# Decay heads: the half without the diagonal first, and the diagonal block transposed as two 64-row tiles

## The edit

The half (bank) that has no diagonal block is computed first in every slot, so that the one with the diagonal is always the second. The diagonal block is then transposed as two tiles of 64 rows by 128 columns, each giving 64 columns of the bank: first the tile in the half of the array that `shifted` of this slot uses, then the one in the other half. Between the two, TensorE waits on a new semaphore (`near_mm`) that the first of them increments. Both stand at the end of the slot, whichever half the diagonal is in.

```diff
-    def use_of(i, half):
+    def use_of(i, turn):
         turns = min((i + TURN) // U + 1, NP)
-        return 2 * i + half + turns
+        return 2 * i + turn + turns
+
+    def turn_of(t, half):
+        return half ^ 1 ^ (t // G)
...
-            def shifted(i, half):
+            def shifted(i, turn):
                 p, t, r = i // U, i % U // 2, i % 2
-                u = use_of(i, half)
-                if half == 0 and i % U == 0:
+                u, half = use_of(i, turn), turn_of(t, turn)
+                if turn == 0 and i % U == 0:
...
-                if cut == after:
+                if turn == 0:
                     x.then_inc(x_mm, 1)
 
-            def diagonal(i):
+            def diagonal(i, z):
+
                 p, t, r = i // U, i % U // 2, i % 2
-                u = use_of(i, t // G)
+                u = use_of(i, 1)
+                at_z = slice(z, z + P // 2)
+                lo = t % G * P + z
                 pe.wait_ge(dg_ok, START + p * U + 2 * t + 2 - r)
-                nc.tensor.transpose(ps_x[u % NX][:, t % G * P:(t % G + 1) * P], DG[p % 3][:, r * TB + t, :],
-                                    ident[:, :]).then_inc(x_mm, 1)
+                return nc.tensor.transpose(ps_x[u % NX][:, lo:lo + P // 2], DG[p % 3][at_z, r * TB + t, :],
+                                           ident[at_z, at_z])
+
+            def rest_of_diagonal(i):
+                pe.wait_ge(near_mm, START + i + 1)
+                diagonal(i, (1 - i % 2) * 64).then_inc(x_mm, 1)
...
-                        j, w = 2 * r + half, 4 * (p * TB + t) + 2 * r + half
-                        pe.wait_ge(e_ok, START + use_of(2 * (p * TB + t) + r, half) + 1)
+                        j, turn = 2 * r + half, turn_of(t, half)
+                        w = 4 * (p * TB + t) + 2 * r + turn
+                        pe.wait_ge(e_ok, START + use_of(2 * (p * TB + t) + r, turn) + 1)
...
-                diag = i % U // 2 // G
-                for half in range(2):
-                    if ahead < N:
-                        score(ahead, half)
-                    shifted(i, half)
-                    if half == diag and diag == 0:
-                        diagonal(i)
-                if diag == 1:
-                    diagonal(i)
+                if ahead < N:
+                    score(ahead, 0)
+                shifted(i, 0)
+                if ahead < N:
+                    score(ahead, 1)
+                shifted(i, 1)
+                diagonal(i, i % 2 * 64).then_inc(near_mm, 1)
+                rest_of_diagonal(i)
                 if i % 2 == 1 and i >= 3:
                     values((i - 3) // U, (i - 3) % U // 2)
```

More of the change, by code:

```diff
@@ L1954, in heads_decay @@
     x_mm, e_ok, pv_mm, ov_ok = ph.sem("x_mm"), ph.sem("e_ok"), ph.sem("pv_mm"), ph.sem("ov_ok")
-    nr_ok, table_ok = ph.sem("nr_ok"), ph.sem("table_ok")
+    nr_ok, table_ok, near_mm = ph.sem("nr_ok"), ph.sem("table_ok"), ph.sem("near_mm")
     N = NP * U
@@ L2076, in exps @@
             def exps(i):
-                for half in range(2):
-                    u, n = use_of(i, half), 2 * i + half
+                for turn in range(2):
+                    u, n = use_of(i, turn), 2 * i + turn
                     act.wait_ge(x_mm, START + u + 1)
```

## The program it belongs to

```python
scores = jnp.einsum('bhqd,bhkd->bhqk', qh, k_rec) / math.sqrt(d)
t = jnp.arange(s, dtype=jnp.float32)
decay = jnp.exp(-LAMBDA_DECAY * jnp.abs(t[:, None] - t[None, :]))
scores = scores * decay[None, None, :, :]
attn = jax.nn.softmax(scores, axis=-1)
out = jnp.einsum('bhqk,bhkd->bhqd', attn, v_rec)
```

## Baseline

| what | before |
|---|---|
| time, median of 3 runs (lowest to highest) | 3156.83 us (3154.75 to 3157.5) |
| the profiled execution: its own time / its span | 3161.07 us / 3159.3 us |
| busy over the span: TensorE, VectorE, ScalarE, GpSimd | 88%, 61%, 49%, 31% |
| first and last start of a `shifted` matmul (L2141) | 169.6 us, 931.9 us |
| 512 diagonal transposes (L2150), busy, mean of one | 169.3 us, 331 ns |

### Its profile

One profiled execution on the slowest core, in us unless ns is written; L12 is line 12 of the kernel. 1 busy time (PEld: TensorE's weight loads), 2 busy tenths in 40 slices (PEclk: granted clock), 3 DMA queues, 4 the chain that ended last, 5 costly groups with the idle time before them and its releaser, 6 DMA issues. The chain is left out here.

```text
span 3159.3 us, 47927 instructions
## 1 busy us (share of the span) xinstructions
PE 2780.3 (88%) x15714; PEld 1691.8 (54%) x15761; DVE 1916.0 (61%) x4248; ACT 1542.8 (49%) x2936; POOL 970.6 (31%) x1386
## 2 busy tenths in 40 slices
PE   8999999999998199998887099998769998997889
PEld 3444444444435088997454088997434554544543
DVE  7678878878726844443555844443876663527852
ACT  4257777777761045543212044543435665255644
POOL 4322222222211045543101044544354443120121
PEclk9989999999999599999898599999888999998989
DMA  8722222222214134433102144433454442200001
GB/s 293 234 62 64 71 77 64 71 77 64 73 33 144 44 105 86 89 80 60 40 0 89 48 111 84 90 80 60 114 136 112 108 104 70 67 1 0 0 7 47
DMA packets 185014, 249.79 MB, mean 79 GB/s; under 512 B 40904, under 2 KB 129736, under 8 KB 184800
## 3 DMA queue, kind: packets, MB, share of 16 engines
q1 hardware_dynamic: 153024, 212.12, 22.4%
q0 software_dynamic: 30720, 33.98, 6.6%
q10 hardware_dynamic: 1056, 1.02, 0.1%
HBM read 154.49 MB, written 90.92 MB: 78 GB/s over the span
## 5 line engine op out<-in xcount | busy, mean ns | idle before, releaser
L2058 DVE CUSTOM_DVE_ANT_0 s0Ah_SD<-s0Ah_ps_s,s0Ah_table 128x1024 f32<-128x1024 f32 x512 | 608.2, 1223 | 153.6 <-PE s0Ah_ps_s L2116 151.9
L2082 ACT ACTIVATE s0Ah_PM<-s0Ah_ps_x 128x512 f32<-128x512 f32 x1024 | 530.2, 602 | 190.7 <-PE s0Ah_ps_x L2141 99.8
L2116 PE MATMUL s0Ah_ps_s<-s0Ah_plus_k,s0Ah_plus_q 48*128 48x512 f32 x1024 | 410.9, 462 | 0.5 <-DVE s0Ah_mx L2058 0.5
L2038 POOL TENSOR_TENSOR s0Ah_DG<-s0Ah_SD,s0Ah_mx 128x128 f32<-128x128 f32 x512 | 204.6, 400 | 551.9 <-DVE s0Ah_mx L2058 551.9
L2116 PEld LDWEIGHTS s0Ah_ps_s<-s0Ah_plus_k,s0Ah_plus_q 48*128 48x128 f32 x1024 | 162.1, 187 | 240.7 <-DVE s0Ah_mx L2058 156.5
L2161 PE MATMUL s0Ah_ps_v<-s0Ah_PM,s0A_V 128*17 128x512 f32 x2048 | 273.7, 607 | 0.0
L2141 PE MATMUL s0Ah_ps_x<-s0Ah_plus_q,s0Ah_plus_k 50*128 50x512 f32 (+3 forms) x640 | 237.0, 387 | 0.0
L2141 PE MATMUL s0Ah_ps_x<-s0Ah_minus_q,s0Ah_minus_k 50*128 50x512 f32 (+3 forms) x640 | 219.9, 392 | 0.0
L2339 DVE CUSTOM_DVE_ANT_0 s4Ch_SD<-s4Ch_ps_s,s4Ch_table 128x264 f32<-128x264 f32 x448 | 168.4, 429 | 83.1 <-PE s4Ch_ps_s L2420 80.5
L2368 ACT ACTIVATE s4Ch_PM<-s4Ch_ps_x 128x512 f32<-128x512 f32 (+1 forms) x256 | 131.1, 564 | 114.4 <-PE s4Ch_ps_x L2447 114.3
L2150 PE MATMUL s0Ah_ps_x<-top_ident,s0Ah_DG 128*128 128x128 f32 x512 | 169.3, 331 | 0.0
(11 more groups left out here) (461 smaller groups left out, 6639.5 us busy)
## 6 DMA issues: line engine op xcount, KB each, us to landing
s1W_raw_w<-in_L_ffn_w SPq DMA_DIRECT2D x16, 1024.0 KB
s3W_raw_w<-in_L_ffn_w SPq DMA_DIRECT2D x16, 1024.0 KB
s0A_parts<-s0Ap_sp_top SPq DMA_DIRECT2D x24, 512.0 KB
s0A_parts<-s0Ap_sp_rest SPq DMA_DIRECT2D x24, 512.0 KB
s0Ah_plus_q<-s0A_parts SPq DMA_DIRECT2D x64, 128.0 KB, 2.6
s0Ah_plus_k<-s0A_parts SPq DMA_DIRECT2D x64, 128.0 KB, 3.0
s0Ah_minus_q<-s0A_parts SPq DMA_DIRECT2D x64, 112.0 KB, 2.6
s0Ah_minus_k<-s0A_parts SPq DMA_DIRECT2D x64, 112.0 KB, 2.8
```

The costliest lines, as they stand in the source:

```text
L2038: nc.gpsimd.tensor_tensor(DG[p % 3][:, r * TB + t, :], SD[i % NSD][:, t * P:(t + 1) * P], mx[p % 3][:, r * TB + t:r * TB + t + 1].to_broad ...
L2058: nc.vector.tensor_tensor_reduce(SD[i % NSD][:, :], ps_s[i % 2][:, :, :].rearrange("p a n -> p (a n)"), table[:, (TB - 1 - t) * P:(TB - 1 ...
L2082: nc.scalar.activation(PM[n % NPB][:, :], ps_x[u % NX][:, :], ACT.Exp).then_inc(e_ok, 1)
L2116: x = nc.tensor.matmul(ps_s[i % 2][:, half, :], q[at(r), t * P:(t + 1) * P], k[at(r), half * GT:(half + 1) * GT], start=True, stop=True)
```

## Expected

The prediction took TensorE's own stream to bound the kernel. Per pair of slots, +0.16 us for the tiles less about 0.02 for the reordering, times 256, gave +36 us: 3192 us, range 3135 to 3240 us.

## Measured

Run time stayed within half a per cent, up by 0.49%.

| what | before | after |
|---|---|---|
| time, median of 38 runs each | 3157.49 us | 3170.16 us |
| ratio after / before | | 1.0049, 95% interval 1.0036 to 1.0062 |
| span of the profiled execution | 3159.3 us | 3167.3 us |
| steady stretch of the stage: one pair of heads (16 slots) | 23.62 us | 24.15 us |

The change makes the kernel 0.4 to 0.5% slower: the medians are 12.7 us apart, and the ratio stands for 15.5 us.

A forecast was written before the change was run, and what follows sets the result against it.

The forecast's parts named there:

- TensorE's stream sets the pace, and the change lengthens it: Where the change acts, TensorE is busy 100.00 of 100 us, VectorE 80.11, ScalarE 74.14; TensorE's stream length counts.
- the cost of the tiles and their wait: At the diagonal's transpose: second tile adds 0.16 us in slots before the values, about 0.0 in the others.
- less about 0.02 for the shorter waits of the reordered halves: In each pair of slots, computing the half without the diagonal first shortens waits, taking off about 0.02 us.
- The way to the other side: At the transpose: tiles run beside scores, wait nearly free; 31 us less, 3126 us; chance 0.26 of faster by over 0.2%.

## Afterwards

### Why the prediction was half right

Forecast were 3192 us, 36 more than before; measured are 3170.16 us, 12.7 more. The way and the mechanism were right, the size was not.

**The main cause.** TensorE's wait between the two 64-row tiles makes the kernel slower. In a kernel that differs from the changed one only in that both tiles come from the same 64 rows (its steady time, 24.16 us for a pair of heads or 16 slots, is that of the change, 24.15), taking the wait away moved the time from 3169.9 to 3093.3 us and the pair of heads to 21.76 us, 32 x 2.40 = 77 us. The new order alone, with the whole transpose, is worth 22 us the other way (3132.6 us against 3154.5 in the same series, 22.92 us a pair of heads against 23.62). The split into tiles without the wait would be worth about 37 more (22.92 to 21.76), as far as two tiles of the same rows can stand for it. Together -22 - 37 + 77 is +18 us; the steady stretches of the two traces give +17. This split of the sum goes by one order of the steps. In the other order, the tiles with their wait put into the old order cost 7 us in the steady stretches (23.85), and the new order on top of them costs 10 more.

**Right: TensorE's stream sets the pace, and the change lengthens it.** It was busy 100.00 of 100 us before and has 4.77 us of holes after, and 138 us of waits of one tile for the other appear in the trace.

**Right: the cost of the tiles and their wait.** The forecast was +0.16 us for a pair of slots. Against the kernel that has the new order and the whole transpose, the change takes 24.15 - 22.92 = 1.23 us more for eight pairs of slots, 0.15 each. In part that is luck. In every pair of slots the tiles cost about 0.12 us, and 0.24 come once in a pair of heads, when the values of block 0 take 1.22 us in place of 0.98; that was not forecast. The start of the second tile was put at 0.30 us after the first and is 0.32 before a score and 0.28 before the values; how much of that is the semaphore no run shows. The cost falls on the slots before the values, as forecast: 1.12 us where the same slot took 0.92. The others, put at nothing, gain: 0.83 us where it was 0.91.

**Wrong: "less about 0.02 for the shorter waits of the reordered halves".** This term of the sum was mis-sized, and with it the forecast of +36 us. The new order alone takes 0.70 us from eight pairs of slots, 0.09 from each on average and not 0.02: 0.20 or 0.21 in three of the four blocks with the diagonal in the first half, 0.09 in the fourth, nothing in the other four. I had read the two kinds of slot as one, from a slot with the diagonal in the second half. The rows show that they differ. A score/shifted pair alone between two operations of the whole array takes 0.42 us; two in a row take 0.66. The whole transpose in the middle of the slot cut the runs short; at the end of the slot it does not. With the order alone, the distance fell from 3.03 to 2.82 us, which is what the runs' lengths give. So 256 x (0.16 - 0.02) = +36 should have been 256 x (0.15 - 0.09), which unrounded is +17 us.

**Not foreseen: the start of the stage.** The profiled execution of before spends some 24 us at half clock there and its first pair of heads takes 9.9 us more than the steady ones; that of after loses 1.3. The measured medians have lost clock in them too: the six later executions of before with a mean clock of 0.937 or 0.938 took 3149.3 to 3150.8 us, the changed kernel's with such a clock mostly 3168 to 3171, some 19 us apart and near the 17 of the steady stretch with the 1.6 that the end of the stage adds, while the medians are 12.7 us apart. Where the executions without a profile lose their clock is not shown: the kernel with the order alone had full clock at the start of the stage and still a mean of 0.934, and its part behind the stage took 2229.9 us, where before and after took 2224.9 and 2222.2. Why before loses clock more often was not tested.

**The way to the other side.** It was a nearly free wait with tiles that run beside the scores, 3126 us. The half about the tiles is true, more so than estimated: without the wait a second tile of the same rows starts 0.06 us after the first, not 0.16. The half about the wait is false: it costs 0.15 us a slot.

**Two ways round the wait that did not work.** With the second tile moved behind the next score everywhere, the wait for the first tile fell to 25.8 us, but the bank was finished behind the values, and waits for ScalarE of 119.6 us took its place; a pair of heads took 25.50 us, the kernel 3229.2. With it behind the score only where no values follow, the steady time stayed at 24.15 us: the second tile started 0.32 us after the first in either order, and shifted came behind it.

Whether the wait itself could be left out is not shown. The Trainium skill, TensorEngine Tiling (Array Packing), section "Gotcha 1: PSUM Pressure", says that different row tiles cannot access the same PSUM bank simultaneously and that software has to synchronize them. Two tiles of different rows in one bank without a wait were not tried, so no run here shows what would come of it.

### What to carry to other kernels

Splitting an operation into tiles for the two halves of the array paid here only without a wait between the two tiles: the wait (0.3 us from start to start, 0.15 us a slot net) cost 77 us, more than the 37 that the split was worth. Before splitting, look at the order: with the operations of the whole array next to each other, so that the tiled matmuls between them stand in runs of two, the kernel was 22 us faster and needed no tile and no semaphore. Gains that remove the same cost do not add up: with the tiles already in, the same order cost 10 us. And read one slot of every kind in a loop, not one slot: the distance from one fixed operation to the next, listed over a full period, shows at once which are the slow ones.

### What the runs showed that was not expected

- Tiles in the same rows follow each other after 0.06 us (start to start) for 64 columns, where the operation behind the whole transpose of 128 columns starts after 0.25 us.
- A tiled score/shifted pair has a price that depends on its neighbours: 0.42 us alone, 0.33 us each in a run of two.
- A wait right before the values of block 0 goes with 1.22 us for them in place of 0.98, in all three kernels that have it there.
- The granted clock fell to 0.50 at the start of this stage in the profiled executions of the kernel before (about 24 us) and of the tiles in the old order (about 80 us), for about 3 us in that of the change, and stayed at 1.00 from 174 to 204 us in that of the order alone. In the trace of before TensorE had waited 0.48 us for VectorE at 171.7 us, shortly ahead of it; whether that has to do with it stays open.
